# Order of the work at the boundary between the first feed-forward layer and attention, in an eight-core macaron kernel

### What does this kernel compute?

```python
x = L0_attn_x                                    # (2, 4096, 4096) f32
x = x + 0.5 * _L0_ffn_ref(_layernorm(x), W_base, b_base, W_router, A, B)
x = x + _L0_attn_ref(_layernorm(x), Wq, Wk, Wv, Wo)
x = x + 0.5 * _L0_ffn_ref(_layernorm(x), W_base, b_base, W_router, A, B)

# _L0_ffn_ref: x @ W_base.T + b_base, plus a low-rank part of 8 experts (top 2, R = 16)
# _L0_attn_ref: 32 query heads, one key/value head of 128 columns
Q = (x @ Wq.T).reshape(B, S, H, DH).transpose(0, 2, 1, 3)
K = x @ Wk.T
V = x @ Wv.T
Qr = Q * cos + _rotate_half(Q) * sin
Kr = K * cos + _rotate_half(K) * sin
out = _sliding_window_attn(Qr, Kr, V, SCALE, 512)    # sigmoid scores, normalised, blended windows
return out.transpose(0, 2, 1, 3).reshape(B, S, HD) @ Wo.T
```

### What does the change do?

Five moves, all in the boundary. The casts of the value weights, with the load of query tile 0 behind them, go behind the statistics' copies of the last output group (`f1_lev(31, 1, ...)`); the casts of query tile 0 go behind `stat_done(1)` and `tables(2, 0)`. The load of query tile 1 is called last. The tables of tile 1 are called ahead of the last eight pairs instead of behind the value matmul. The transposes of tile 0's values go ahead of tile 1's value matmul. The last pair (n = 47) is centred on VectorE instead of GpSimd.

```diff
@@ x1_center
-                f1, n, t, c, sl, sk, xc[t], MB[t][0], bm[t], xdone[t], POOL if n % 4 == 3 else DVE)
+                f1, n, t, c, sl, sk, xc[t], MB[t][0], bm[t], xdone[t], POOL if n % 4 == 3 and n < 44 else DVE)
@@ end of the first layer
     x1_center(2)
     f1_lev(30, 1, g, mm)
-    wcast()
-    WQ = {0: wload(wq_h[0])}
     g, tok, mm = f1_last(31, 1, at(18, lambda: f1_late(1, 0, c2_end)))
     wt_done[W[31]]["end"] = tok
     x1_center(3)
     f1_lev(31, 1, g, mm)
     wcast()
+    WQ = {0: wload(wq_h[0])}
     xdone[1] = tok
@@ keys and values of tiles 2 and 0
     stat_done(1, late_end)
     tb2 = tables(2, 0)
     cs_load(1, 0)
+    wcast()
     x1_center(7)
...
     x1_center(5)
-    WQ[1] = wload(wq_h[1])
     tb0 = tables(0, 1)
     kv_mm(0, 1)
     v_trans(2)
     k_evac(0, tb0)
-    x1_center(4)
+    x1_center(3)
     v_evac(0)
-    x1_center(7)
+    tb1 = tables(1, 0)
+    x1_center(8)
+    WQ[1] = wload(wq_h[1])
     pr.emit(DVE, lambda v: v.memset(vext[:, :, 129:130], 0.0))
@@ head 0 and tile 1
     kv_mm(1, 0)
     wt_done[Wk]["end"] = kv_pe[(1, 0)]
     wcast()
+    v_trans(0)
     kv_mm(1, 1)
     wt_done[Wv]["end"] = kv_pe[(1, 1)]
-    v_trans(0)
-    tb1 = tables(1, 0)
     k_evac(1, tb1)
     v_evac(1)
     v_trans(1)
```

### Where does the old version spend its time?

The page is one execution under the profiler, slowest core; times in us unless marked ns, Lnnn a source line. Parts: engine busy times, 40 slices in busy tenths (PEclk is TensorE's granted clock), DMA queues, the critical chain, the costliest instruction groups (busy, mean ns, idle before and its releaser), DMA issues.

```text
span 2434.5 us, 37489 instructions; the slowest of 8 cores (2422.1 to 2434.5 us)
## 1 busy us (share of the span) xinstructions
PE 2303.2 (95%) x13024; PEld 1161.9 (48%) x13256; DVE 1268.4 (52%) x2129; ACT 1012.3 (42%) x1324; POOL 627.4 (26%) x602
## 2 busy tenths in 40 slices
PE   5799999999999979999999999989999998999998
PEld 5584444444444425555555555434444444444444
DVE  4342212212122466666666666578888237556655
ACT  5443222222222316666666666633444343233331
POOL 0113444444442321111111111144555421000000
PEclk8899999999999989999999999999999999999999
DMA  9736554455474873333333333457777897677774
GB/s 311 243 136 211 178 177 163 159 181 186 178 242 151 286 258 104 105 105 105 105 105 105 104 105 105 146 208 256 264 255 264 295 304 250 226 253 244 246 256 146
DMA packets 115754, 469.83 MB, mean 193 GB/s; under 512 B 13680, under 2 KB 13936, under 8 KB 78192
## 3 DMA queue, kind: packets, MB, share of 16 engines
q1 hardware_dynamic: 97648, 408.69, 50.6%
q0 software_dynamic: 17920, 58.73, 6.1%
HBM read 408.65 MB, written 58.72 MB: 192 GB/s over the span
## 4 chain that ended last, share of the span: by engine, by line
PE 84%; DMA 5%; DVE 3%; issue 2%; DVEq 2%; ACT 2%; SPq 1%; POOL 0%; ACTq 0%; POOLq 0%
PE PS L344 29%; PE PS L570 26%; PE PS L1216 16%; PE PS L1274 4%; PE PS L1255 3%; DVEq L49 2%; DMA arena<-xp 1%; PE PS L684 1%; DMA arena<-x1h 1%; PE PS L426 1%; PE PS L666 1%; DMA arena<-wo 1%; PE PS L359 1%; SPq L44 1%; PE PS L710 1%
## 5 line engine op out<-in xcount | busy, mean ns | idle before, releaser
L344 PE MATMUL PS<-arena 128*128 128x512 bf16 x3605 | 816.0, 381 | 9.9 <-DVE arena L460 5.7
L570 PE MATMUL PS<-arena 128*128 128x512 bf16 x2854 | 638.0, 381 | 14.2 <-DVE arena L466 11.0
L272 ACT ACTIVATE arena<-arena 128x2048 bf16<-128x2048 f32 (+1 forms) x332 | 509.9, 1574 | 309.7 <-DMA arena<-wb 137.9
L344 PEld LDWEIGHTS PS<-arena 128*128 128x128 bf16 x3678 | 360.9, 98 | 442.0 <-issue 18.1
L1216 PE MATMUL PS<-arena 128*128 128x512 bf16 x1963 | 539.9, 379 | 3.6 <-issue 0.2
L570 PEld LDWEIGHTS PS<-arena 128*128 128x128 bf16 x2912 | 285.8, 98 | 358.0 <-issue 17.2
L457 DVE TENSOR_TENSOR PS<-PS,arena 128x512 f32<-128x512 f32 x160 | 111.8, 699 | 493.2 <-PE PS L426 459.5
L481 ACT ACTIVATE arena<-arena 128x512 f32<-128x512 f32 x145 | 91.0, 628 | 566.6 <-DVE arena L460 420.2
L1216 PEld LDWEIGHTS PS<-arena 128*128 128x128 bf16 x2048 | 190.1, 98 | 146.6 <-issue 1.6
L1101 POOL TENSOR_TENSOR arena<-arena 128x512 bf16<-128x512 f32 x64 | 81.0, 1266 | 577.9 <-DVE arena L1288 540.2
L1258 ACT ACTIVATE arena<-PS 128x512 bf16<-128x512 f32 x384 | 214.7, 604 | 27.3 <-PE PS L1255 27.2
(11 more groups left out here) (126 smaller groups left out, 1661.9 us busy)
## 6 DMA issues: line engine op xcount, KB each, us to landing
arena<-wb SPq DMA_DIRECT2D x128, 1024.0 KB, 7.6
arena<-wq SPq DMA_DIRECT2D x64, 1024.0 KB, 5.1
arena<-wo SPq DMA_DIRECT2D x64, 1024.0 KB, 6.8
arena<-xp SPq DMA_DIRECT2D x24, 1024.0 KB, 13.3
arena<-xr SPq DMA_DIRECT2D x96, 256.0 KB, 3.0
x1h<-arena POOLq DMA_DIRECT2D x96, 256.0 KB, 3.7
arena<-x1h SPq DMA_DIRECT2D x48, 512.0 KB, 11.8
arena<-x1h SPq DMA_DIRECT2D x64, 256.0 KB, 4.1
```

The source lines that it names most:

```text
L272: a.activation(d, s, ACT.Copy), ws if j == 0 else [])
L344: tok = pr.emit(PE, lambda t, c=c, b=b, w=w, n=n, fin=fin, r=rhs_t: t.matmul(bank(b), w[c // 16][:, c % 16, :], r[:, c, :], start=(n == 0) ...
L570: tok = pr.emit(PE, lambda q, c=c, last=last: q.matmul(bank(b), w[:, c, :], r[:, c, :], start=(c == 0), stop=last), [bank_free.get(b)] + l ...
```

### What were the times without the change?

| | |
|---|---|
| median of 3 runs | 2439.57 us (2438.27 to 2441.22) |
| profiled execution, its own time | 2436.0 us |
| its span, slowest core (of 2422.1 to 2434.5) | 2434.5 us |
| TensorE matmul busy | 2303.2 us, 95% of the span |
| VectorE, ScalarE, GpSimd busy | 52%, 42%, 26% |
| from 810 to 900 us: TensorE busy, by slices of 10 us | 9.95, 9.95, 7.16, 9.95, 3.93, 9.95, 9.89, 3.67, 10.00 us |
| from 900 to 910 us: TensorE busy | 3.96 us |

### What was expected?

TensorE is short of data at the boundary, and attention is bound by TensorE. The terms 1.1 + 5.3 - 0.24 = 6.2 us give about 2433.4 us; the prediction was 2433.2 us, between 2428 and 2437.5.

### Faster or slower?

About level: a run takes 0.34% less time than it did.

The changed kernel takes 2434.2 us (median of 7 runs) against 2440.24 us of the kernel before, run beside it; the ratio is 0.9966 with a 95% interval of 0.9952 to 0.9979, that is 8.3 us less (5.1 to 11.7). In some executions the cores of a die run longer at a lower clock (three of the changed kernel's seven runs, 2481 to 2802 us): the ratios leave these out, the medians do not, and of the profile of the late half with the pair on GpSimd only the four cores of the other die are read. The profiled executions agree in the direction: the slowest core's span falls from 2434.5 to 2429.1 us, the mean of the eight from 2427.9 to 2424.2.

A forecast was written before the change was run, and what follows sets the result against it.

The forecast's parts named there:

- main term: Between tile 1's value matmul and its value transposes: VectorE's work fits beside the matmul, saving 5.3 us of 6.05.
- The tail: End of boundary: tables and transposes moved ahead save 5.3 us; tile 0's transposes ahead of the value matmul cost 0.24 us.
- The last pair: End of the read-back: centring on VectorE takes 1.23 us instead of 2.35 on GpSimd, saving 1.1 us.
- Nothing from freeing VectorE of its wait of 10.6 us on ScalarE: Casts' new place in the boundary: almost no gain, since DMA bandwidth holds the read-back and pairs land at old times.
- Nothing from the load of query tile 1: Load queue in the boundary: the load keeps its place, all pairs being issued ahead of it, and moves nothing.
- That TensorE passes the gain on to the end: Attention stage after the boundary: bound by TensorE, it passes the 6.2 us on to the kernel's end.
- The clock as the way to the other side: Before the last pairs: TensorE's clock falls sooner, tile 1's value matmul runs at the lower level; 2441 us; slower: chance 0.04.

The follow-up runs named there:

- late half with the pair on GpSimd: Against the kernel before: tile 0's value transposes and tile 1's tables moved earlier, all casts and the last pair's centring on GpSimd unchanged; ratio 0.9965 (0.9943 to 0.9988).
- the kernel with only the other half: Against the kernel before: tile 0's value transposes and tile 1's tables earlier, last pair on VectorE, casts unchanged; 2426.4 us against 2437.6, ratio 0.9958.

### Why was the prediction right?

The main cause of the gain is the order of TensorE's and VectorE's lists at the end of the boundary. In the kernel before, the transposes of tile 0's values stood behind tile 1's value matmul, and on VectorE the tables and the keys of tile 1 stood behind those transposes; TensorE then idled 6.05 us between the value matmul and the next transposes. With transposes and tables moved ahead, and the casts left alone, this wait is 0.94 us and the kernel takes 2426.4 us against 2437.6 (ratio 0.9958, 0.9943 to 0.9972), 10.2 us less; with the last pair left on GpSimd as well it is still 8.5 us less (ratio 0.9965, 0.9943 to 0.9988). The forecast had this cause, and the main term of its sum was right.

- **The tail, 5.3 us forecast less 0.24 for the moved transposes.** Right: the wait between tile 1's value matmul and its transposes fell from 6.05 to 0.95 us as a mean of the cores, 5.1 us. Most of it is the place of four transposes: with them moved alone the wait is 1.87 us. The rest needs the tables ahead of the casts of query tile 1.

- **The last pair, 1.1 us forecast from 2.35 us on GpSimd against 1.23 on VectorE.** The reason failed in the changed kernel. The term took for granted that VectorE would still be waiting for data when the last pair lands. That holds in the old order: with the last pair moved alone its centring ends 29.3 us behind pair 31, the last pair of tile 0, instead of 30.7. With the tables ahead of eight pairs VectorE has a backlog. In the changed kernel (core 2) it runs seven pairs without a gap, to 888.80 us:

```profile
880.79 8.01 DVE L924 TENSOR_TENSOR arena<-arena,PS 128x1024 bf16<-128x1024 f32 x7 [0.16 <-issue]
```

  The pair's worth in this order is read from two kernels with transposes and tables moved and the casts left alone, which differ only in that pair. With it on VectorE its centring ends 29.7 us behind pair 31, with it on GpSimd 30.0 (means of four cores): 0.3 to 0.4 us is left of the 1.1. Tile 1's value matmul then takes 7.9 us against 8.6, for which the forecast had no term. Their times, 2424.8 to 2427.4 us against 2427.7 to 2430.6, do not overlap, but the intervals of their ratios do, so that the move pays there is likely and not shown.

- **Nothing from freeing VectorE of its wait of 10.6 us on ScalarE.** Right: with the casts' move alone the ratio is 0.9992 (0.9982 to 1.0003) and the first score starts at 907.7 us against 907.3. The reason given, that the pairs land when the DMA brings them, holds for the last pair of tile 0, which was centred at 856.7 us with the move and at 856.2 in the kernel with only the other half.

- **Nothing from the load of query tile 1.** Right: with this load in either place in the source every engine has the same list.

- **That TensorE passes the gain on to the end.** Right within the spread: from the first score to the end a core takes 1520.6 us before and 1521.7 in the changed kernel, means of the cores, and 1519.0 to 1522.2 over all the kernels of this document.

- **The clock as the way to the other side.** The forecast feared that TensorE, idle longer ahead of the last pairs, would run tile 1's value matmul at the lower level. Half of it is seen, at another place, at tile 0: in 850 to 870 us the granted clock was 0.57 to 0.76 on the eight cores, where it was 0.83 to 0.96 before, and tile 0's matmuls took 1.7 us more behind their last pair. That was absorbed ahead of the last pairs. In the stretch that counts the opposite came. Stretches of core 2 (us, then busy us of PE, PEld, DVE, ACT, POOL, then the granted clock, DMA share and GB/s) before:

```profile
880.00:884.00 4.00, 1.35 (x4) 0.41 (x5) 0.00 (x0) 0.00 (x0) 2.34 (x1) 0.81 1.00 335
884.00:888.00 4.00, 4.00 (x16) 1.64 (x15) 0.00 (x0) 3.65 (x3) 0.00 (x0) 0.76 0.47 133
...
896.00:900.00 4.00, 1.68 (x7) 1.00 (x9) 3.07 (x6) 0.00 (x0) 0.00 (x0) 0.52 0.71 252
```

  and after:

```profile
880.00:884.00 4.00, 3.14 (x14) 0.94 (x11) 3.84 (x5) 0.00 (x0) 2.79 (x1) 1.00 0.99 313
884.00:888.00 4.00, 2.39 (x9) 0.70 (x10) 4.00 (x5) 0.00 (x0) 0.00 (x0) 1.00 1.06 359
...
896.00:900.00 4.00, 3.05 (x19) 1.33 (x17) 2.56 (x5) 2.00 (x2) 0.00 (x0) 1.00 0.80 260
```

  In the kernel before, TensorE idled 2.61 us for the last pair, on GpSimd, and 34 matmuls behind it took 8.80 us. In the changed kernel VectorE hands over a pair every 1.13 us, TensorE works 2.39 us of 4 with no gap over 0.54 us, and the granted clock stays at 1.00. Tile 1's value matmul and what is left of the keys took 8.0 us behind the last centring instead of 9.8. The pace of VectorE alone does not explain this: with the same pace, but a gap of 2.16 us ahead of it, core 2 of the kernel with the casts left alone was down at 0.50:

```profile
884.00:888.00 4.00, 3.90 (x10) 1.00 (x9) 3.81 (x5) 0.00 (x0) 0.00 (x0) 0.50 1.03 346
```

  Yet its stretch behind the last centring took 8.1 us, for the clock was back by then (0.94 in 888 to 892 us). Two moves go with the 1.8 us. With the tables at their old place this stretch takes 9.8, 9.0 and 10.0 us in the three kernels that centre the last pair on GpSimd and 8.8 in the one that centres it on VectorE; with the tables early it takes 8.6 us on GpSimd and 8.1, 8.1 and 8.0 on VectorE. The query matmuls behind the last transposes were faster too (5.0 us to the first score instead of 5.7); this goes with the shorter wait ahead of them, since it is also 5.0 us with the four transposes moved alone, and behind the wait of 5.8 us the granted clock was 0.52. These 2.5 us were in no term.

The sum as measured in the profiles, by stretches: tile 0's last pair 3.4 us later; 1.8 us more for the lower clock on tile 0; then 2.5 us less up to the last centring, 1.8 less up to the end of the value matmul, 5.1 less in the wait, 0.7 less up to the first score: 4.9 us together. Without the first of these it is 8.3 us, which is also the time's (5.1 to 11.7). At least 1.8 of the 3.4 us is a spread between executions of the same program up to there, and the kernel before was itself the earliest of four such executions (855.1 to 857.0 us); whether any of it is a cost of the moved casts stays open.

So the main term was right by its mechanism, and that the total came so near was in part luck. The sum gives 6.2 us, 2433.4 us (the 2433.2 us on record has no working). It had nothing for the clock, which gave 2.5 us in the tail and took 1.8 at tile 0, and it had the last pair's 1.1 us for a reason that no longer held.

### What carries over to other kernels?

When an engine idles behind a matmul, look for what its releaser had been waiting for: a small instruction of the waiting engine itself, placed too late in its own list, can hold a whole chain on another engine; moving it cost 0.2 us here and took 4.2 us off the wait. Price an operation's move to a faster engine only after asking whether that engine will be waiting when the data comes; with a backlog 0.4 of 1.1 us was left. A freed wait ahead of a stretch that is bound by the DMA brought nothing, and cost clock there: the matmuls waited for each pair, at 0.50 of the full clock in 850 to 860 us, and took 1.7 us more behind their last pair. When executions start a stretch a few us apart, compare the stretches from a common landmark and not the times at which they start.

### What did the runs show of the hardware?

TensorE's clock in these rows: with 2.39 us busy of 4 and no gap over 0.54 us the granted clock stayed at 1.00 (2.4 GHz; 32 matmuls of 512 columns took 6.92 us). In the kernel before (core 2) TensorE was idle from 880.63 to 883.24 us, and the granted clock was 0.81 in 880 to 884 us and 0.76 in 884 to 888, that is the lower level (1.2 GHz) for a part of each. With the casts left alone (core 2) it was idle for 2.16 us, to 881.11, and the granted clock was 0.71 in 880 to 884 us and 0.50 in 884 to 888, although TensorE was busy 3.90 us of those last 4; in 888 to 892 us it was back at 0.94.

VectorE and GpSimd block each other. In the changed kernel (core 1) the last operation of the keys of tile 0, 128x512 with both inputs in SBUF, took 2.78 us, where the same operation took 0.69 us behind it with GpSimd idle; it ends 0.55 us after GpSimd's centring does. The other way round, on core 2 a centring on GpSimd that began at 880.06 us, 0.11 us after a multiplication for the tables on VectorE (128x512, both inputs in SBUF, 0.68 us), took 2.79 us instead of 2.35. The rows of core 1:

```profile
877.34 2.35 POOL L924 TENSOR_TENSOR arena<-arena 128x1024 bf16<-128x1024 f32 x1 [4.30 <-DMA arena<-x1h]
877.46 2.78 DVE L1100 TENSOR_TENSOR arena<-arena 128x512 bf16<-128x512 f32 x1
...
896.43 0.69 DVE L1100 TENSOR_TENSOR arena<-arena 128x512 bf16<-128x512 f32 x1
```

The Trainium skill, page "SBUF — State Buffer", section "Who interferes with whom", says that a VectorE instruction with two SBUF inputs and a GpSimd instruction that reads SBUF exclude each other for a whole instruction. The trace agrees: 2.35 - 0.12 + 0.55 us make the 2.78. The centring on VectorE, with its mean in PSUM, ran at 1.22 us beside GpSimd's.
